# Third cross-attention of a perceiver: set-up with column tiles, head norms taken by rows, self part placed inside the first step

## What was changed

In the third cross-attention, the order of the first weight pieces is changed. Each query or key projection becomes one block of 128 partitions: even heads in the lower 64, odd heads in the upper 64, from matmuls in two column tiles. Mean and variance of a head are then taken along its row by VectorE straight from PSUM, the inverse deviation by GpSimd, and the normalised block is turned once. The self part's scores, softmax and product are called between the chunks of the main loop's first step. The means of the key weights are taken off per group instead of for all groups ahead. In the second cross-attention ScalarE makes four of the seven copies instead of two, and the order on TensorE and VectorE moves. The context is loaded again in two halves, earlier. The diff, cut to its core; of the set-up of the third cross-attention the removed lines stand in the listing above and are left out here:

```diff
+    + [(6, "x2_qx0", 2048), (6, "x2_qx1", 2048), (6, "x2_q0", 2048), (6, "x2_q1", 2048), (6, "x2_k", 2048),
@@ second cross-attention: TensorE, VectorE, ScalarE
-        X1_BY_ACT = (1, 4)
+        X1_BY_ACT = {2: (1,), 5: (3,), 6: (5,)}
+        X1_COPIED_BY_ACT = (1, 3, 5, 6)
...
                 turn(j, 1)
                 weigh(j, 0)
                 turn(j, 2)
+                weigh(j, 1)
                 if more:
                     scores(j + 1, 2)
-                weigh(j, 1)
                 turn(j, 3)
                 weigh(j, 2)
+                turn(j, 4)
                 if more:
                     scores(j + 1, 3)
-                turn(j, 4)
                 weigh(j, 3)
                 turn(j, 5)
                 weigh(j, 4)
...
                 copy(j, 0)
                 if more:
                     score(j + 1, 1)
+                copy(j, 2)
                 if j > 0:
                     finish(j - 1)
-                copy(j, 2)
                 if more:
                     score(j + 1, 2)
-                copy(j, 3)
+                copy(j, 4)
                 if more:
                     score(j + 1, 3)
                     exp_bias(j + 1)
-                copy(j, 5)
-                copy(j, 6)
                 inverse_sum(j)
             finish(PAIRS - 1)
...
             for j in range(PAIRS):
                 for e in range(PROB_GROUPS):
                     exp(j, e)
-                    if e - 1 in X1_BY_ACT:
-                        x1_copy(act, act.copy, j, e - 1)
+                    if e == 0 and j > 0:
+                        x1_copy(act, act.copy, j - 1, PROB_GROUPS - 1)
+                    for turned in X1_BY_ACT.get(e, ()):
+                        x1_copy(act, act.copy, j, turned)
+            x1_copy(act, act.copy, PAIRS - 1, PROB_GROUPS - 1)
             out_scalar(act, 3)
@@ third cross-attention, TensorE
+            def block(i):
+
+                name, which, _ = x2_blocks[i]
+                weights_here(pe, name)
+                if i == 2:
+                    pe.wait_ge(sem("x2_in_ready"), since("x2_in_ready", 2))
+                for k in range(KT):
+                    heads = W(name)[:, 1024 * k:1024 * k + 1024].rearrange("p (j e n) -> p j e n", e=2, n=GD)
+                    for e in range(2):
+                        ins = pe.matmul(ps[rows_of(e), i, :], x2_in[:, which, k, :], heads[:, :, e, :], start=k == 0, stop=k == KT - 1,
+                                        skip_group_check=True)
+                        if i > 0 and k == 0 and e == 0:
+
+                            ins.then_inc(weights_used, 1)
+                ins.then_inc(sem("x2_block_psum"), 1)
+
+            def turn(i):
+                pe.wait_ge(sem("x2_block_normed"), i + 1)
+                if i >= 2:
+                    pe.wait_ge(sem("x2_heads_ready"), i - 1)
                 for h in range(4):
+                    ins = pe.transpose(ps[:, 6 + i % 2, 128 * h:128 * h + 128], x2_normed[i % 2][:, h, :], C("ident"))
+                ins.then_inc(sem("x2_block_turned"), 1)
...
+            def core_scores():
+
+                pe.wait_ge(sem("x2_heads_ready"), 5)
+                pe.wait_ge(sem("x2_v_ready"), since("x2_v_ready", 1))
+                for g in range(GROUPS):
+                    ins = pe.matmul(ps[:, 5, T * g:T * g + T], x2_q_heads[:, 128 * g:128 * g + 128], x2_k_heads[:, T * g:T * g + T],
+                                    start=True, stop=True)
+                    if g == 0:
                         ins.then_inc(weights_used, 1)
+                ins.then_inc(sem("x2_core_psum"), 1)
...
+            block(0)
+            block(1)
+            block(2)
+            turn(0)
+            block(3)
+            turn(1)
+            block(4)
+            constant(0)
+            turn(2)
+            constant(1)
+            block(5)
+            pe.wait_ge(sem("ctxT_in"), 16 * KT)
+            pe.wait_ge(sem("x2_const_ready"), since("x2_const_ready", 2))
             keys(0, 0)
+            turn(3)
             keys(0, 1)
+            turn(4)
             keys(0, 2)
             pe.wait_ge(sem("x2_mean_ready"), since("x2_mean_ready", 1))
+            pe.wait_ge(sem("x2_heads_ready"), 4)
             variance(0, 0)
             scores(0, 0)
+            step(0, None, 1, {1: core_scores, 3: core_turn, 5: core_out})
+            pe.wait_ge(sem("x2_core_done"), since("x2_core_done", 1))
             pe.wait_ge(sem("ctxN_in"), 16)
@@ third cross-attention, VectorE
+            def moments_of(i):
+
+                dve.wait_ge(sem("x2_block_psum"), i + 1)
+                for h in range(4):
+                    ins = dve.bn_stats(x2_bn[i % 2][:, h, :], ps[:, i, 128 * h:128 * h + 128])
+                link(dve, "dve", ins)
+                for h in range(4):
+                    ins = dve.bn_aggr(x2_moments[i][:, h, :], x2_bn[i % 2][:, h, :])
+                link(dve, "dve", ins)
+                t = x2_blocks[i][2]
+                dve.tensor_scalar(x2_block_var[i], x2_moments[i][:, :, 1], x2_sq_scale[:, t:t + 1], LN_EPS, ALU.mult, ALU.add)\
+                   .then_inc(sem("x2_block_var"), 1)
+
+            def normalise(i):
+
+                dve.wait_ge(sem("x2_block_inverse"), i + 1)
+                for h in range(4):
+                    ins = dve.tensor_scalar(x2_normed[i][:, h, :], ps[:, i, 128 * h:128 * h + 128], x2_moments[i][:, h, 0:1],
+                                            x2_block_inv[i][:, h:h + 1], ALU.subtract, ALU.mult)
+                ins.then_inc(sem("x2_block_normed"), 1)
+
+            def shift_of(i):
+
+                dve.wait_ge(sem("x2_block_inverse"), i + 1)
+                dve.scalar_tensor_tensor(x2_block_shift[i], x2_moments[i][:, :, 0], -1.0, x2_block_inv[i], ALU.mult, ALU.mult)\
+                   .then_inc(sem("x2_block_shift"), 1)
+
...
             def key_weights(g, before=None):
+
                 if before is not None:
                     dve.wait_ge(sem("x2_keys_psum"), before * NC + NC)
-                dve.tensor_copy(x2_wk, wks[:, :, ds(g * GD, GD)]).then_inc(sem("x2_wk_ready"), 1)
+                of_group = wks[:, :, ds(g * GD, GD)]
+                dve.tensor_reduce(x2_wk_mean, of_group, AX, ALU.add).then_inc(sem("x2_wk_sum"), 1)
+                dve.wait_ge(sem("x2_wk_sum"), g * 2 + 1)
+                dve.tensor_scalar(x2_wk_mean, x2_wk_mean, 1.0 / GD, None, ALU.mult).then_inc(sem("x2_wk_sum"), 1)
+                dve.wait_ge(sem("x2_wk_sum"), g * 2 + 2)
+                dve.tensor_tensor(x2_wk, of_group, spread(x2_wk_mean, 2, GD), ALU.subtract).then_inc(sem("x2_wk_ready"), 1)
...
+            moments_of(0)
+            moments_of(1)
+            normalise(0)
+            normalise(1)
+            moments_of(2)
+            moments_of(3)
+            shift_of(2)
+            queries(0)
+            weights_here(dve, "x2_kx")
             key_weights(0)
+            queries(1)
+            moments_of(4)
+            shift_of(3)
+            dve.wait_ge(sem("x2_const_ready"), since("x2_const_ready", 2))
             tile(0)
             low_half(0, 0)
+            shift_of(4)
             read_var(0, 0)
             low_half(0, 1)
+            step(0, None, 1, {1: core_shifted, 2: core_probs})
             weights_here(dve, "x2_vx")
             step(1, 0, 2)
@@ third cross-attention, ScalarE
+            def take_heads(i):
+                act.wait_ge(sem("x2_block_turned"), i + 1)
+                t = x2_blocks[i][2]
+                act.activation(x2_block_heads[i], ps[:, 6 + i % 2, :], ACT.Identity, scale=x2_ln_scale[:, t:t + 1],
+                               bias=V("head_ln")[:, 2 * t + 1:2 * t + 2]).then_inc(sem("x2_heads_ready"), 1)
...
+            act.wait_ge(sem("x2_ln_scale"), 1)
+            take_heads(0)
+            take_heads(1)
+            normalise(2)
+            copy_const(0)
+            copy_const(1)
+            take_heads(2)
+            take_values()
+            normalise(3)
             copy_keys(0, 0)
             square(0, 0)
+            take_heads(3)
+            normalise(4)
             copy_keys(0, 1)
             square(0, 1)
+            take_heads(4)
+            step(0, None, 1, {2: core_exp, 4: core_copyT, 6: core_take})
@@ third cross-attention, GpSimd
+            for i in range(5):
+                pool.wait_ge(sem("x2_block_var"), i + 1)
+                pool.tensor_tensor(x2_block_inv[i], x2_block_var[i], C("neg_half").broadcast_to([128, 4]), ALU.pow)\
+                    .then_inc(sem("x2_block_inverse"), 1)
@@ reloading the context, SyncE
+        def reload_ctxT(sp):
+
+            for k in range(KT):
+                if runs(3):
+                    sp.wait_ge(sem("x1_scores_psum"), since("x1_scores_psum", PARTS * (PAIRS // KT) * (k + 1)))
+                sp.dma_start(ctxT[:, k, :], io["ctxT"][:, k, :]).then_inc(sem("ctxT_in"), 16)
...
+                if name == "f1_lora":
+                    reload_ctxT(sp)
                 if name == "f1_experts0":
```

(4 more changed lines are left out.)

## What the kernel has to compute

```python
# second layer: q, k, v are 16 heads of 16; _fq_* round to 8-bit steps
logits = jnp.einsum('bhnd,bhmd->bhnm', _fq_sym(q), k) ; a = _fq_unsigned(softmax(logits)) ; out = a @ v
# third layer: x is the latent after its own layer norm, cond the context
def _ln(x, w, b):
    mu = jnp.mean(x, axis=-1, keepdims=True)
    var = jnp.mean(jnp.square(x - mu), axis=-1, keepdims=True)
    return (x - mu) * jax.lax.rsqrt(var + EPS) * w + b
q, qx = (_ln(fp8_linear(x, w), ...) for w in (wq, wqx))       # 64 x 16 heads x 128
k, v = _ln(fp8_linear(x, wk), ...), fp8_linear(x, wv)         # 64 x 8 groups x 128
kx, vx = split(cond @ w_kv_x.T) ; kx = _ln(kx, ...)           # 6272 x 8 groups x 128
core = _gqa(q, k, v)                                          # self part, 64 keys
xout = _gqa(qx, kx, vx)                                       # cross part, 6272 keys
out = fp8_linear(concat([core, xout]), wproj)
```

## Baseline

| what | before |
|---|---|
| median of 3 runs | 1170.39 us (1168.82 to 1174.01) |
| the profiled execution | 1170.96 us, span 1169.1 us |
| granted TensorE clock, mean | 0.964 |
| busy TensorE, VectorE, ScalarE | 1069.6, 755.1, 396.1 us |
| busy GpSimd | 153.2 us |

### One profiled run, no edit

How to read it: one execution, slowest core, us unless ns; L and a number is a source line. 1 busy time by engine, 2 the same in 40 slices (tenths; PEclk the granted TensorE clock), 3 DMA queues, 4 the chain that set the end, 5 groups by cost and what they waited for, 6 DMA issues and landing times.

```text
span 1169.1 us, 22182 instructions
## 1 busy us (share of the span) xinstructions
PE 1069.6 (91%) x8373; PEld 708.2 (61%) x8390; DVE 755.1 (65%) x1914; ACT 396.1 (34%) x724; POOL 153.2 (13%) x143
## 2 busy tenths in 40 slices
PE   6999999997777778999899999999999998988888
PEld 4767666754344545346577777777777776743454
DVE  4767676777687744336867676767676767754344
ACT  1333333343176641133333333333333332311203
POOL 0000000001000010001423232323232323000000
PEclk9999999999898779988999999999999999899999
DMA  7100001022100039830000000000000000132530
GB/s 262 36 25 31 24 30 28 12 74 82 58 1 1 1 150 323 298 138 1 1 1 1 1 1 0 0 0 0 0 0 0 0 1 1 72 127 80 212 131 3
DMA packets 17947, 64.61 MB, mean 55 GB/s; under 512 B 1376, under 2 KB 8288, under 8 KB 14432
## 3 DMA queue, kind: packets, MB, share of 16 engines
q1 hardware_dynamic: 17456, 63.08, 15.0%
q10 hardware_dynamic: 432, 0.72, 0.2%
HBM read 63.73 MB, written 0.07 MB: 55 GB/s over the span
## 4 chain that ended last, share of the span: by engine, by line
PE 75%; DVE 9%; issue 8%; POOL 3%; ACT 3%; DMA 1%; SPq 0%; DVEq 0%; POOLq 0%
PE ps L2179 15%; PE ps L2140 11%; PE ps L1462 7%; PE ps L2169 7%; PE ps L1452 4%; PE ps L1473 4%; PE ps L1846 3%; PE ps L1496 2%; POOL x_sum L2651 2%; PE ps L1508 2%; PE ps L2100 2%; ACT wide L2009 1%; PE ps L1861 1%; PE ps L2725 1%; PE ps L502 1%
## 5 line engine op out<-in xcount | busy, mean ns | idle before, releaser
L2179 PE MATMUL ps<-vals,S 128*128 128x257 f32 x784 | 188.1, 383 | 0.7 <-ACT S L2584 0.7
L2140 PE MATMUL ps<-keysT,row_biases_sb 128*128 128x512 f32 (+1 forms) x416 | 185.9, 573 | 0.0
L2651 POOL TENSOR_TENSOR x_sum<-x_max,consts 128x4 f32<-128x4 f32 (+1 forms) x104 | 133.9, 1288 | 380.8 <-DVE x_max L2372 380.8
L2384 DVE SCALAR_TENSOR_TENSOR S<-ps,x_sum,keysT 128x128 f32<-128x128 f32 x392 | 111.0, 345 | 78.2 <-PE ps L2179 67.0
L2179 PEld LDWEIGHTS ps<-vals,S 128*128 128x128 f32 x784 | 143.0, 192 | 18.9 <-issue 1.0
L2584 ACT ACTIVATE S<-S 128x512 f32<-128x512 f32 (+1 forms) x104 | 62.7, 606 | 220.3 <-DVE S L2419 219.8
L2169 PE MATMUL ps<-x_q,x_keys 128*128 128x128 f32 x784 | 112.9, 286 | 0.0
L2140 PEld LDWEIGHTS ps<-keysT,row_biases_sb 128*128 128x128 f32 x416 | 77.2, 192 | 55.9 <-issue 51.6
L2169 PEld LDWEIGHTS ps<-x_q,x_keys 128*128 128x128 f32 x784 | 95.4, 191 | 0.0
L1462 PE MATMUL ps<-ring,S 128*128 128x512 f32 x196 | 92.7, 595 | 0.5 <-DVE ps L1603 0.5
L2572 ACT COPY x_keys<-ps 128x512 f32<-128x512 f32 (+1 forms) x104 | 57.1, 549 | 64.0 <-PE ps L2169 33.2
(11 more groups left out here) (455 smaller groups left out, 1563.2 us busy)
## 6 DMA issues: line engine op xcount, KB each, us to landing
ring<-weights SPq DMA_DIRECT2D x24, 1024.0 KB, 4.9
keysT<-ctxT SPq DMA_DIRECT2D x1, 6272.0 KB, 18.8
vals<-ctxN SPq DMA_DIRECT2D x1, 6272.0 KB, 25.1
S<-ctxT SPq DMA_DIRECT2D x12, 512.0 KB, 3.9
keysT<-weights SPq DMA_DIRECT2D x6, 864.0 KB, 8.6
ring<-weights SPq DMA_DIRECT2D x6, 768.0 KB, 6.4
ring<-weights SPq DMA_DIRECT2D x2, 864.0 KB, 5.4
row_biases_sb<-row_biases SPq DMA_DIRECT2D x1, 1416.0 KB, 12.1
```

The lines of the kernel that those rows point to most:

```text
L2140: ins = pe.matmul(ps[:, c % 3, 0:width(c)], x2_wk[:, k, :], ctxT[:, k, span(c)], start=k == 0, stop=k == KT - 1)
L2179: ins = pe.matmul(bank(6, D + 1), S[:, a:a + TILE], ctx_and_ones[:, SUB * c + s, :], start=c == 0 and s == 0, stop=c == NC - 1 and s == su ...
L2384: ins = dve.scalar_tensor_tensor(S[:, a:a + TILE], ps[:, 3 + c % 2, 128 * s:128 * s + 128], x2_inv[:, c % 2, s:s + 1], x2_tile_const, ALU. ...
L2651: pool.tensor_tensor(x2_inv[:, c % 2, 0:n], x2_var[:, c % 2, 0:n], C("neg_half").broadcast_to([128, n]), ALU.pow)\
```

## Timing with the edit

New time over old: 0.9636, so faster.

The changed kernel takes 1126.28 us (median, 1125.22 to 1129.53) against 1169.91 us of the kernel before beside it: ratio 0.9636, 95% interval 0.9606 to 0.9667, or 43.6 us less. The profiled execution took 1126.49 us, its span is 1124.7 us (before 1169.1).

The account below looks back on a forecast made before the run. Neither stage was taken as bound by one engine's work; engines wait for each other in turn. Set-up -40, given back +6 and second cross-attention -8 sum to -42 us, so 1128 us, range 1113 to 1143.

Parts of the forecast that it names:

- The set-up's 25 us: Third cross-attention: blocks, VectorE statistics, normalising and first keys to first inverse take 25 us instead of 65.7.
- 40 us were to be saved: Third cross-attention: the shortened serial chain from first projection to first inverse deviation saves about 40 us.
- What is given back: Third cross-attention: self part inside the first step and key weights' means per group cost 6 us in the sum.
- 4 us for the self part in the first step: Third cross-attention, main loop: the self part moved inside the first step gives back about 4 us.
- 2 us for the key weights' means per group: Third cross-attention: taking the means of key weights once per group gives back about 2 us.
- The mechanism of the forecast: Second cross-attention: VectorE hands two of five casts (0.62 us each) to ScalarE (0.91 us), saving 1.0 to 1.3 us a pair.
- the 8 us: Second cross-attention: six pairs of heads, each 1.0 to 1.3 us shorter, save about 8 us in all.
- The way to no gain: Both stages: ring, self part and ScalarE together bring all 42 us back, 1170 us; within 0.5% got 0.04.
- a ring of weight slots that can't refill in time: Third cross-attention set-up: four weight slots can't refill fast enough for the shortened projections; part of the 1170 us case.
- the self part stalling the first step: Third cross-attention, main loop: the self part stalls the first step; part of the 1170 us case.
- ScalarE becoming the limit of the second cross-attention: Second cross-attention: added casts make ScalarE the limit, though about 11.3 us a pair was expected; part of the 1170 us case.

## Review

### Why the prediction was right, and where its terms were off

The forecast was 1128 us; 1126.28 was measured, with the gain where it was looked for. The total fits better than its terms: two of them came out near their number by another path than the one forecast.

**The main cause.** The set-up of the third cross-attention was a chain of engines waiting for each other, and the change shortens it from 70.0 us (second norm of the stage to first inverse deviation of its main loop) to 30.9. The largest part are the head statistics: leaving them out of the old kernel takes 22.4 us off it, leaving them out of the new one only 3.9. In the old form squares, means and inverse deviations went through TensorE, ScalarE and VectorE in turn; along the row they are nine short operations of VectorE, 1.5 us a block, with one of GpSimd, taken in part while TensorE makes other blocks. The self part inside the first step is the second part: with it ahead of the step again the kernel took 1134.95 us, 8.7 more. The column tiles are the third: with each block multiplied twice it took 1132.15 us, 5.9 more. The three make 33.1 us; the whole third cross-attention, from its second norm to the norm of the next stage, became 33.7 us shorter (555.0 to 521.3). In the traces of that stretch alone the three are 19.2, 8.8 and 5.8 us. They overlap, so this is a comparison and not an exact split.

Without their head statistics the two set-ups still differ by 18.5 us, 45.9 against 27.4. The place of the self part is about 9.5 of it, by which the first inverse came later with the self part ahead again. The other 9 are all that is left: the projections, for which the old chain needs 26.3 us with their turns (ten of the queries and keys, and two of the values), the means of the key weights, the earlier reload of the context. Of these only the doubled multiplying was tried, and it made the new set-up 6.4 us longer; the fewer copies and turns, the means and the reload were not tried by themselves. No transfer stands on the chain of the old set-up, so the reload is not likely to count there.

**The set-up's 25 us.** Forecast from the first block to the first inverse were 25 us: 2 until the first block, 10 of statistics, 6 of VectorE's other work, 7 from the first keys on; 40 us were to be saved. The trace has 26.7 us (465.75 to 492.46), and the stretch from the norm is 39.1 us shorter. That the sum fits is partly luck, since it took VectorE as the pace throughout. The statistics of five blocks take 7.5 us, and on the chain stand those of the first two, 3.0 us. Behind them TensorE stands on it for 10.9 us, which the sum did not have: turns, constants and three more blocks, the first of them 3.45 us at low clock. The blocks run side by side as read from another stage: 0.22 us a record, where a record took 0.48 us in the old set-up. In the Trainium skill, the page "TensorE: Matmul & The Clock Gate", Part 3 on packing small matmuls, says that matmuls with few output rows can run concurrently in the array, each in its own tile, and that the place of the output in PSUM sets the column tile; this trace agrees, with 24 records in 5.37 us.

**What is given back.** Forecast were 4 us for the self part in the first step and 2 us for the key weights' means per group. The first step became 3.8 us longer than in the old kernel. Of this 3.2 us are chunks held up, near the 4 forecast, though with the self part ahead of the step again it was only 2.0 us shorter. The other 0.6 us stands at its end, where taking the means off the second group's key weights is on the chain and TensorE waits 0.41 us for it. In the later groups the means cost almost nothing: the six group lengths from first weighing to last grew from 351.1 to 351.6 us in all. So about 1.1 of the 2 us shows. A loss that was not foreseen came on top: the second group's keys ran with TensorE near half clock (granted 0.56; 6.53 us for 8 records, against 3.60 before), 1.8 us until the first weighing. It is not a fixed price of the change: with the row statistics taken twice, and all else the same, these records took 3.70 us at full clock.

**The second cross-attention.** Forecast were 8 us, from 1.0 to 1.3 us a pair of heads. In the traces a pair went from 13.6 to 11.8 us, and the stage from 129.0 to 118.4. The mechanism of the forecast, two casts taken from VectorE, explains only part of it: undisturbed pairs went from 12.7 to 11.8 us, 0.9 each, so this part was slightly too large. The step that was missing is the clock. Four of the six old pairs (13.9 to 14.6 us) had been drawn out by TensorE at low clock: groups of eight score records took up to 1.66 us there, and 0.90 to 0.93 in the six pairs after the change. With this stage put back the pairs were at 13.6 us again, the stage 9.9 us longer, and the kernel took 1133.22 us. In the profile of the old kernel without head statistics only two of the six pairs were drawn out, and the stage took 125.2 us. So the stage's gain varies with the clock, and that the 8 us lie near it is partly luck. Why no pair is drawn out in the new order, in any of the five profiles that have it, was not tested.

**The way to no gain.** Three things were feared: a ring of weight slots that can't refill in time, the self part stalling the first step, and ScalarE becoming the limit of the second cross-attention. VectorE waited 1.15 us for the key weights, but the chain does not run over this wait, so the ring cost nothing that the profile shows. It was close: without the statistics the chain has 6.87 us of waiting for these weights. The next saving on the statistics would meet the ring. The self part held up the first step by 2.0 to 3.2 us, less than the 4 forecast. ScalarE came to 11.2 us a pair (89.4 us busy over eight), as forecast, and is now the busiest engine there, with 66.7 of the 70.9 us of six pairs; little room is left for more casts on it.

**What hides part of the gain.** The fourth cross-attention, whose code the change does not touch, took 42.3 us in the profile after and 39.4 before. It is a matter of the clock, told below, and not of the changed reload of the context: with the second cross-attention put back and the early reload kept it took 39.35. In the two profiles it is made up for by the stages ahead of the change, which were 3.0 us shorter in the one after and vary by as much between profiles.

### What to carry to other kernels

Where a stage starts with a chain over several engines, lay the data so that a reduction falls along the row of one engine, even if this means normalising ahead of turning; here it was worth 18.5 us, and multiplying each block a second time cost 5.9. Ask then what comes next on that chain: once the statistics were gone, it was the arrival of weights, only 4 us away. Work moved into a loop that waits costs only what it delays there, here 2.0 us for 9.5 taken off the front. And compare like stretches at like clock: about half of what the second cross-attention gained a pair in the traces was old pairs drawn out at a lower clock.

### What the runs showed of the hardware

TensorE's granted clock changed what terms were worth, in stretches of a few microseconds. Windows of the kernel after, then of the one whose blocks are made twice (columns: stretch, length, busy time and instructions of TensorE, its weight loads, VectorE, ScalarE and GpSimd, granted clock, DMA share, GB/s):

```profile
469.00:473.00 4.00, 2.12 (x10) 0.53 (x8) 3.86 (x23) 0.00 (x0) 2.01 (x2) 1.00 0.87 293
473.95:477.50 3.55, 3.55 (x10) 0.88 (x10) 1.97 (x11) 0.78 (x1) 1.01 (x1) 0.55 0.61 205
478.00:482.20 4.20, 4.20 (x17) 1.47 (x17) 2.89 (x14) 2.87 (x6) 1.25 (x1) 1.00 0.98 341
529.46:536.00 6.54, 6.54 (x10) 2.83 (x11) 4.34 (x12) 1.08 (x2) 0.99 (x1) 0.56 0.00 1
...
1040.00:1082.25 42.25, 37.98 (x223) 19.04 (x224) 13.01 (x41) 6.10 (x19) 0.52 (x2) 0.92 0.42 167
```

```profile
480.00:483.60 3.60, 3.60 (x17) 1.07 (x18) 1.55 (x10) 0.78 (x1) 1.01 (x1) 1.00 0.68 232
```

After the three first blocks TensorE waits 2.2 us for VectorE, and the fourth block runs at 0.55 of the clock, near the 1.2 GHz level: 3.52 us for eight records. Where TensorE had twice the blocks to do and less to wait, the fourth stood at full clock, and two makings of it took 3.58 us; without the statistics, with hardly a wait there, one took 1.94. With the statistics taken twice, and a wait of 4.9 us, it took 3.68. Work added to TensorE there was in part free.

The fourth cross-attention came in two lengths in the profiles of all these kernels: 39.4 us at a granted clock of 1.00 or 42.2 at 0.92 (43.9 in the old kernel without statistics), four profiles each. Kernels with the same code in this stage are on both sides; what decides it stays open. It is as large as some of the terms that the experiments measure, so the stretches of the traces have to be compared too, and not the whole times alone.
